# Local attention and composed feed-forward: row-tiled scores, four-byte composition, one-batch-ahead order

## What was changed

The keys are kept plainly, one column per position. Scores are 32-row matmuls: for each block four of them, each contracting one head group's 32 rows and writing to a PSUM bank of its own; the mask is written once per bank ahead of them. The composition reads its four-byte operands directly, one matmul per chunk; the splits go. All parts and inputs are requested at the start into memory that holds them all. The order is written out without loops: scores go one batch ahead, and chunks of the composition are put between stages. Values have two buffers. The first layer's output is written straight to where it is kept.

```diff
-    kx = sb("kx", [P, NQ, S + WIN])
+    kx = sb("kx", [P, S + WIN])
+SLOT_CHUNKS = ((1, 3), (1, 3), (1, 3), (0, 4), (1, 3), (1, 3), (1, 3), (0, 0))
...
     sync:
+        def load_part(i):
+            cs = slice(i * CB, (i + 1) * CB)
+            sp.dma_start(nar[:, cs, :], narrow_v[:, cs, :]).then_inc(nar_loaded[i], 16)
+            sp.dma_start(wid[:, cs, :], wide_v[:, cs, :]).then_inc(wid_loaded[i], 16)
+        load_part(0)
+        sp.dma_start(xr[:, :, :], x_v).then_inc(resid_loaded, 16)
+        sp.dma_start(xT[:, 2:B, HALO:HALO + S], xt[:, 2:B, :]).then_inc(xrest_loaded, 16)
+        sp.dma_start(ident[:, :], eye).then_inc(ident_loaded, 16)
+        for i in range(1, PARTS):
+            load_part(i)
...
     tensor:
         def scores(b):
-            pe.wait_ge(qk_placed, 8 * (b + 1))
-            for u in range(2):
-                for n in range(HALF):
-                    m = u * HALF + n
-                    o = scores_ps(u)[:, n // 2, (n % 2) * NQ * KW:(n % 2 + 1) * NQ * KW]
-                    kind = 0 if m == 0 else 2 if m == BLOCKS - 1 else 1
-                    pe.matmul(o, qx[:, m, :, :], kx[:, :, m * QB:m * QB + KW],
-                              start=True, stop=False)
-                    mm = pe.matmul(o, ident_bf[:, :], band_bf[:, kind, :, :], start=False, stop=True)
-                    if n % 2 == 1:
+            if b == 0:
+                pe.wait_ge(masks_made, 4)
+                pe.wait_ge(kx_cleared, 1)
+            else:
+                pe.wait_ge(shifted, 2 * b)
+            pe.wait_ge(qk_placed, (NQ + 1) * (b + 1))
+            for j in range(NQ):
+                r = slice(QB * j, QB * (j + 1))
+                pe.matmul(s_ps[:, j, :], pick_bf[r, :], band_bf[r, :, :], start=True, stop=False,
+                          skip_group_check=True)
+            for m in range(BLOCKS):
+                for j in range(NQ):
+                    r = slice(QB * j, QB * (j + 1))
+                    mm = pe.matmul(s_ps[:, j, m * KW:(m + 1) * KW], qx[r, m, :, :], kx[r, m * QB:m * QB + KW],
+                                   start=False, stop=(m == BLOCKS - 1), skip_group_check=True)
+                    if m == BLOCKS - 1 and j % 2 == 1:
                         mm.then_inc(scored, 1)
-        def compose(b, start=False, stop=False):
-            pe.wait_ge(wide_low[0], b + 1)
-            pe.wait_ge(wide_low[1], b + 1)
-            pe.wait_ge(narrow_low, b + 1)
-            for c in range(CB):
-                high = widh[:, bass.ds(b % 2, 1), c, :].rearrange("p a f -> p (a f)")
-                low = widl[:, bass.ds(b % 2, 1), c, :].rearrange("p a f -> p (a f)")
-                pe.matmul(w_ps, narh[:, c, :], high, start=(start and c == 0), stop=False, skip_group_check=True)
-                pe.matmul(w_ps, narh[:, c, :], low, start=False, stop=False, skip_group_check=True)
-                mm = pe.matmul(w_ps, narl[:, c, :], high,
-                               start=False, stop=(stop and c == CB - 1), skip_group_check=True)
-            mm.then_inc(composed, 1)
+        def compose(count):
+            for c in range(done_chunks[0], done_chunks[0] + count):
+                if c % CB == 0:
+                    pe.wait_ge(nar_scaled, c // CB + 1)
+                    pe.wait_ge(wid_loaded[c // CB], 16)
+                if c == CH:
+                    pe.wait_ge(w1_split, 1)
+                mm = pe.matmul(w_ps, nar[:, c, :], wid[:, c, :], start=(c % CH == 0), stop=(c % CH == CH - 1),
+                               skip_group_check=True)
+                if c % CH == CH - 1:
+                    mm.then_inc(composed, 1)
+            done_chunks[0] += count
...
+        scores(0)
+        project(1)
+        compose(FIRST_CHUNKS)
+        for b in range(B):
+            if b + 1 < B:
+                scores(b + 1)
+            if b >= 1:
+                project_out(b - 1)
+            if b >= 2:
+                turn_x1(b - 2)
+            compose(SLOT_CHUNKS[b][0])
+            if b + 1 < B:
+                values(b + 1)
+            else:
+                pe.wait_ge(shifted, 2 * B)
+                ff_in(0, 0)
+                ff_in(0, 1)
+            if b == 0:
+                pe.wait_ge(rowb_made, 1)
+            attend(b)
+            if b + 2 < B:
+                project(b + 2)
+            compose(SLOT_CHUNKS[b][1])
...
     scalar:
         def place_qk(b):
             act.wait_ge(qk_ready, 2 * (b + 1))
             for u in range(NQ):
                 act.activation(qx[:, :, u, :], q_ps.rearrange("p (m q) -> p m q", q=QB), ACT.Identity,
                                bias=bqm[:, u:u + 1],
                                scale=qm[:, u:u + 1]).then_inc(qk_placed, 1)
-            if isinstance(b, int) and b == 0:
-                return
-            for j in range(NQ):
-                r = slice(QB * j, QB * (j + 1))
-                act.activation(kx[r, j, HALO:HALO + S], k_ps(False)[r, :], ACT.Identity,
-                               bias=bqkv[r, 1:2]).then_inc(qk_placed, 1)
+            if b > 0:
+                act.activation(kx[:, HALO:HALO + S], k_ps(b), ACT.Identity,
+                               bias=bqkv[:, 1:2]).then_inc(qk_placed, 1)
-        def split_wide(b, n):
-            act.wait_ge(parts_loaded[1], 16 * (b + 1))
-            if not (isinstance(b, int) and b < 2):
-                act.wait_ge(composed, b - 1)
-            act.activation(wide(widh, b, n), wide_loaded(b, n), ACT.Copy).then_inc(wide_high[n], 1)
-        def split_narrow(b):
-            act.wait_ge(narrow_scaled, b + 1)
-            if not (isinstance(b, int) and b == 0):
-                act.wait_ge(composed, b)
-            act.activation(narh[:, :, :], narw[:, :, :], ACT.Copy).then_inc(narrow_high, 1)
...
+            exponentials(b, 0)
+            exponentials(b, 1)
+            if b == 3:
+                act.wait_ge(composed, 1)
+                act.activation(w1h[:, :], w_ps, ACT.Copy).then_inc(w1_copied, 1)
+            if b >= 2:
+                copy_x1T(b - 2)
+            if b + 1 < B:
+                place_v(b + 1)
+            if b + 2 < B:
+                place_qk(b + 2)
...
     vector:
-        def shift(b, u):
-            s4 = scores_ps(u).rearrange("p c (g k) -> p c g k", k=KW)
-            t3 = top[:, u, :].rearrange("p (c g) -> p c g", c=2)
-            for c in range(2):
-                dve.wait_ge(scored, 4 * b + 2 * u + c + 1)
-                dve.tensor_reduce(t3[:, c, :], s4[:, c, :, :], AX.X, ALU.max).then_inc(max_found, 1)
-            dve.wait_ge(max_found, 4 * b + 2 * u + 2)
-            dve.tensor_tensor(pr[:, u, :, 0:KW].rearrange("p (c g) k -> p c g k", c=2), s4,
-                              t3.unsqueeze(3).broadcast_to([P, 2, HALF * NQ // 2, KW]),
-                              ALU.subtract).then_inc(shifted, 1)
+        def shift(b):
+            for n in range(2):
+                s4 = s_ps[:, 2 * n:2 * n + 2, :].rearrange("p c (m k) -> p c m k", k=KW)
+                t3 = top[:, 2 * n:2 * n + 2, :]
+                dve.wait_ge(scored, 2 * b + n + 1)
+                dve.tensor_reduce(t3, s4, AX.X, ALU.max).then_inc(max_found, 1)
+                dve.wait_ge(max_found, 2 * b + n + 1)
+                dve.tensor_tensor(pr[:, 2 * n:2 * n + 2, :, 0:KW], s4,
+                                  t3.unsqueeze(3).broadcast_to([P, 2, BLOCKS, KW]),
+                                  ALU.subtract).then_inc(shifted, 1)
-        def split_wide(b):
-            dve.wait_ge(wide_high[0], b + 1)
-            dve.tensor_tensor(wide(widl, b, 0), wide_loaded(b, 0), wide(widh, b, 0),
-                              ALU.subtract).then_inc(wide_low[0], 1)
...
+            shift(b)
+            if b >= 1:
+                normalise(b - 1)
+            turn_p(b, 0)
+            if b >= 1:
+                add_residual(b - 1)
+            turn_p(b, 1)
+            if b >= 1:
+                moments(b - 1)
+            if b == 3:
+                dve.wait_ge(w1_copied, 1)
+                dve.tensor_tensor(w1l[:, :], w_ps, w1h[:, :], ALU.subtract).then_inc(w1_split, 1)
+            if b >= 2:
+                split_x1T(b - 2)
...
     gpsimd:
-        def scale_parts(b):
-            pool.wait_ge(parts_loaded[0], 16 * (b + 1))
-            if not (isinstance(b, int) and b == 0):
-                pool.wait_ge(narrow_low, b)
-            cs = bass.ds(b * CB, CB)
-            pool.tensor_tensor(narw[:, :, :], nar[:, cs, :],
-                               wcol[:, cs].unsqueeze(2).broadcast_to([P, CB, D]),
-                               ALU.mult).then_inc(narrow_scaled, 1)
-        def split_parts(b):
-            pool.wait_ge(wide_high[1], b + 1)
-            pool.tensor_tensor(wide(widl, b, 1), wide_loaded(b, 1), wide(widh, b, 1),
-                               ALU.subtract).then_inc(wide_low[1], 1)
-            pool.wait_ge(narrow_high, b + 1)
-            pool.tensor_tensor(narl[:, :, :], narw[:, :, :], narh[:, :, :], ALU.subtract).then_inc(narrow_low, 1)
```

(183 more changed lines are left out.)

438 lines of the change are left out of this document (170 added, 268 removed).

## The program it belongs to

```python
# x: (8, 256, 128); 16 heads of 8; a query sees keys at most 8 positions away
qkv = x @ w_qkv.T + b_qkv
scores = q @ k.T / sqrt(8) + sliding_mask          # |i - j| <= 8, else -inf
x = layernorm(x + (softmax(scores) @ v) @ w_out.T + b_out)
# composed weights: all 32 low-rank parts, rank 64
W1 = sum_k softmax(fc1_logits)[k] * fc1_A[k] @ fc1_B[k]     # 128 x 512
W2 = sum_k softmax(fc2_logits)[k] * fc2_A[k] @ fc2_B[k]     # 512 x 128
x = layernorm(x + gelu(x @ W1) @ W2)
```

## The kernel as it stood

| what | value |
|---|---|
| time, median of three runs | 136.53 us (134.29 to 138.29) |
| span of the profiled execution | 132.3 us |
| busy: PE, DVE, ACT, POOL | 116.8, 99.1, 90.3, 73.3 us |
| busy in 64 to 77 us (of 13.0): PE, DVE, ACT, POOL | 12.33, 11.39, 12.01, 10.10 us |
| mean granted TensorE clock | 0.981 of full speed |
| second batch's scores start | 22.94 us |
| one step of two neighbouring batches (L870) starts | 71.73 and 82.91 us |
| ACT copies into `widh`, `narh` (L557, x16, each 1053 ns; L564, x8, 632 ns) | about 22 us |
| POOL low halves (L851, L854) | 19.2 and 11.8 us |
| DVE per batch: maximum (L661) 4 x 546 ns, subtraction (L663) 2 x 957, transposes (L700) 3 x 875 | 6.7 us |
| DVE per batch: low half of the wide part (L689) | 1.2 us |

### One profiled run, no edit

One profiled execution on the slowest core, in us unless ns is written; L12 is line 12 of the kernel. 1 busy time (PEld: TensorE's weight loads), 2 busy tenths in 40 slices (PEclk: granted clock), 3 DMA queues, 4 the chain that ended last, 5 costly groups with the idle time before them and its releaser, 6 DMA issues.

```text
span 132.3 us, 5341 instructions
## 1 busy us (share of the span) xinstructions
PE 116.8 (88%) x2163; PEld 96.8 (73%) x2164; DVE 99.1 (75%) x232; ACT 90.3 (68%) x163; POOL 73.3 (55%) x91
## 2 busy tenths in 40 slices
PE   6984789979889999998998999999899999999940
PEld 2563558868768777886886888779688988999940
DVE  6528984887997899699999969969996425554581
ACT  4370899889899779959979995995757416151500
POOL 4203595877399398568738939875705363030341
PEclk9999779999999999999999999999999999999997
DMA  3579883947670164076039210000000000202022
GB/s 94 141 226 333 253 292 97 339 125 289 142 286 24 48 208 185 0 182 259 1 94 258 95 32 13 0 0 0 0 5 7 0 0 2 79 0 79 5 79 79
DMA packets 13713, 14.38 MB, mean 109 GB/s; under 512 B 1152, under 2 KB 9088, under 8 KB 13696
## 3 DMA queue, kind: packets, MB, share of 16 engines
q1 hardware_dynamic: 12832, 13.97, 33.7%
q10 hardware_dynamic: 864, 0.17, 0.7%
HBM read 13.09 MB, written 1.05 MB: 107 GB/s over the span
## 4 chain that ended last, share of the span: by engine, by line
PE 25%; issue 19%; POOL 19%; DMA 17%; ACT 8%; DVE 4%; SPq 3%; POOLq 2%; DVEq 0%; ACTq 0%
DMA wid<-in_wide 17%; POOL widl L851 7%; PE ps L456 5%; PE ps L392 3%; PE ps L394 3%; POOL x L870 3%; PE ps L393 3%; POOL x L867 3%; PE ps L491 3%; POOL narw L844 2%; ACT widh L557 2%; PE ps L383 1%; PE ps L381 1%; PE ps L382 1%; ACT qx L525 1%
## 5 line engine op out<-in xcount | busy, mean ns | idle before, releaser
L322 PE MATMUL ps<-kx,qx 128*128 128x192 f32 x128 | 29.0, 344 | 1.4 <-ACT qx L525 0.7
L322 PEld LDWEIGHTS ps<-kx,qx 128*128 128x128 f32 x128 | 19.4, 191 | 5.8 <-issue 1.3
L851 POOL TENSOR_TENSOR widl<-wid,widh (+1 forms) x8 | 19.2, 2395 | 6.0 <-ACT widh L557 5.3
L700 DVE STREAM_TRANSPOSE pT<-pr 128x512 f32<-128x512 f32 (+1 forms) x24 | 20.4, 875 | 1.3 <-ACT pr L545 1.0
L854 POOL TENSOR_TENSOR narl<-narw,narh 128x512 fp32r<-128x512 f32 x8 | 11.8, 1470 | 14.3 <-ACT narh L564 14.3
L557 ACT ACTIVATE widh<-wid 128x1024 fp32r<-128x1024 f32 (+1 forms) x16 | 16.8, 1053 | 4.0 <-DMA wid<-in_wide 3.9
L539 ACT ACTIVATE vx<-ps 32x288 f32<-32x288 f32 x32 | 13.5, 423 | 7.4 <-DVE cx L708 6.8
L525 ACT ACTIVATE qx<-ps,bqm,qm 128x256 f32<-128x256 f32 x32 | 15.4, 566 | 2.5 <-PE ps L301 2.5
L661 DVE TENSOR_REDUCE top<-ps 128x8 f32<-128x384 f32 x32 | 16.2, 546 | 0.5 <-PE ps L324 0.3
L324 PE MATMUL ps<-band_bf,ident_bf 128*128 128x192 bf16 x64 | 15.7, 246 | 0.0
L663 DVE TENSOR_TENSOR pr<-ps,top 128x768 f32<-128x768 f32 x16 | 15.3, 957 | 0.5
(11 more groups left out here) (87 smaller groups left out, 212.5 us busy)
## 6 DMA issues: line engine op xcount, KB each, us to landing
wid<-in_wide SPq DMA_DIRECT2D x8, 1024.0 KB, 6.3
nar<-in_narrow SPq DMA_DIRECT2D x8, 256.0 KB, 3.4
xT<-in_x_t SPq DMA_DIRECT2D x8, 128.0 KB, 3.5
out<-yo SPq DMA_DIRECT2D x3, 256.0 KB, 2.3
out<-yo SPq DMA_DIRECT2D x2, 128.0 KB, 1.8
wqkT<-in_w_qk_t SPq DMA_DIRECT2D x1, 128.0 KB, 2.1
band_f<-c_band SPq DMA_DIRECT2D x1, 72.0 KB, 2.6
wvT<-in_w_v_t SPq DMA_DIRECT2D x1, 64.0 KB, 2.6
```

Source lines behind the costliest of these rows:

```text
L322: pe.matmul(o, qx[:, m, :, :], kx[:, :, m * QB:m * QB + KW], start=True, stop=False)
L700: dve.transpose(pT[:, u, blocks, :, :, :].rearrange("p n j w q -> p (n j w q)"), pr[:, u, g, :].rearrange("p g k -> p (g k)")).then_inc(p_ ...
L851: pool.tensor_tensor(wide(widl, b, 1), wide_loaded(b, 1), wide(widh, b, 1), ALU.subtract).then_inc(wide_low[1], 1)
```

## Measured

Run time went up by 6.0%.

The changed kernel takes 142.66 us (141.45 to 143.18, four runs) against a median of 136.19 us (134.29 to 138.29) of before in the same comparison. Some executions of a kernel fall into a slower state, as two of those four of before did; over the others the ratio is 1.060, with a 95% interval of 1.053 to 1.066. It is slower. Its profiled execution took 142.66 us with a span of 140.9 us, 8.6 us more than the span before.

What follows compares the result with a forecast made beforehand. The prediction took TensorE to bound the batch stage, about 10.5 of 11.2 us per batch. It summed 136.5 - 5 (rounds) - 5 (start) - 1 (tail) to about 126 us, range 117 to 135.

Steps and rivals of the forecast that it cites:

- 5 us from shorter rounds: Batch stage: batches 11.2 us apart come down to a period of about 10.5, saving 5 us in seven batches.
- 5 us from an earlier start: Start: with everything requested up front and no split, the second batch's scores start earlier than 22.9 us, saving 5 us.
- 1 us from the tail: From the last attention on: the stretch stays TensorE's, and 1 us of waits goes.
- TensorE's work in a round, 10.3 us: Batch stage: TensorE fills 10.3 us per batch, with composition 0.7 us dearer and scores at 2.6 us instead of 3.5.
- a period of 10.5 us: Batch stage: batches follow each other about 10.5 us apart, with TensorE filling 10.3 us of that.
- The scores were put at 2.6 us: Scores of one batch on TensorE: 2.6 us taken on average, against 3.5 us before.
- a good case of 1.5: Scores: if four row tiles run side by side, 1.5 us per batch, and VectorE sets a period near 10 us.
- a bad one of 3.3: Scores: if loads of row tiles share one path, 3.3 us per batch with the masks, no gain.
- loads one after another were reckoned at 0.047: Scores: if loads of row tiles share one path, a load of 128 columns costs about 0.047 us.
- A chunk of the composition takes 0.86 us, as forecast: Composition on TensorE: a 512-column four-byte chunk takes 0.86 us instead of 0.69, adding 0.7 us per batch.
- The start was forecast at 17 to 18 us for the second batch's scores: Start: requests up front and no split bring the second batch's scores from 22.9 to 17 to 18 us.
- The end was taken as unchanged: From the last attention on: the tail stays TensorE's, with only 1 us of waits saved.

## Looking back

### Why the prediction was wrong

The forecast was 126 us, faster; measured were 142.7 us, 6% slower than before. It was the sum of three terms: 5 us from shorter rounds (the stretch from one batch's scores to the next one's), 5 us from an earlier start, and 1 us from the tail.

**The main cause, and the step that failed: TensorE ran out of code inside the attention, and the forecast had no term for it.** It took TensorE's work in a round, 10.3 us, and made a period of 10.5 us of it, so that 0.2 us were left for all waits. In the six rounds between the second and the last batch's scores there were 8.0 us of gaps, of 1.0 to 2.8 us, in which TensorE waited for nothing that the profile names. With a sixth, which did not reach the end, they make 8.9 us. Each goes with one 16 KB packet on the instruction queue; work resumes 2.1 to 2.7 us after the packet's start, while the instructions still held last 1.4 us or less; an attention goes through its 256 instructions in 1.5 us. When the small transfers are moved and everything comes earlier, five of the six gaps open at the same places in the code.

Two runs show the cause. With the attention in half as many instructions (half of its sum is left out) the gaps left it, and the kernel took 133.7 us, a ratio of 0.988 to before instead of 1.060, 9.7 us less. The attention itself is 2.4 us shorter by that (8 times 0.3), the rounds lost 6.2 us of gaps, and the start was 2.9 us earlier in the profiled execution because a transfer landed earlier. And in the old kernel, with TensorE's program written out, 98 tiny matmuls put at the start, which move the borders of the pieces of code and no work, brought gaps of 6.2 us into four attentions, and the time rose by 2.8 us. Written out without them, it fetched 17 packets and lost nothing (ratio 1.001). The Trainium skill, Runtime: NRT & Kernel Launch, section Instruction fetch mechanics, says that code comes in 16 KiB blocks of 256 instructions and that crossing a border is mostly hidden. The packets here have that size; hidden they were in the old order, and not in the new one.

Without its 8.0 us of gaps the changed kernel's span would be 132.9 us against 132.3 of before, about level; that is worked out, not measured, since no run took away the gaps alone. The old trace could not show them: it has 0.8 us of such waits inside the batches. Its attention was the same burst of instructions, but fetches fell elsewhere.

**The period itself was forecast well.** Without gaps the rounds are 10.4 us on average against the 10.5 forecast, and the six save the 5.0 us that seven were to save. In part this is luck, two errors that cancel. The scores were put at 2.6 us, between a good case of 1.5 and a bad one of 3.3, and take 2.0 us: 64 short passes of 32-row tiles, loads included, take 1.7 us, 0.027 us a pair, where loads one after another were reckoned at 0.047. But the first round lost 0.9 us in its two projections alone to a stretch of lower clock behind its gap. A chunk of the composition takes 0.86 us, as forecast. The undisturbed round is 10.0 us: TensorE is busy for 9.7 of them, and a ring of stages through TensorE, VectorE and ScalarE is as long. With chunks cut to 0.69 us that round stayed at 9.9 us, with a wait of 0.4 us for the keys, and the kernel's time fell by only 0.2%. With a chunk moved from beside ScalarE's work into the attention the round grew to 11.1 us and the kernel to 144.8 us, though the gaps shrank.

**The start was forecast at 17 to 18 us for the second batch's scores; it was 24.3 us, so that 1.4 us were lost and not 5 gained.** The argument was that requesting everything at once brings the first part sooner. It came later: the first wide part landed at 16.5 us against 13.6 before. SyncE was held for 10.9 us at the request of the inputs behind it, and asked for the second wide part at 18.2 us, against 14.1 us before. Two things came on top. The small output weights, which a product ahead of the first scores needs, landed only at 13.0 us; TensorE had idled 6.5 us, and its clock was at 1.2 GHz from about 12 to 22 us, so that the first scores took 3.5 us and not 1.9. In three other executions with the same order of transfers these weights landed at 9.8 to 11.9 us and the second scores started at 21.3 to 22.9 us, still 3 us and more late. With the weights moved to the front the second scores started at 19.9 us, with 6.2 us of waits for wide parts in their place, and the kernel gained under 1%: six rounds then took 2.7 us more, through later wide parts and one wait for code of 2.8 us, in the stretch to about 46 us in which the transfers were full. The same instruction had almost no gap in the changed kernel, where it came after the loads.

**The end was taken as unchanged.** From the last batch's scores to the end of its attention it is 14.9 us against 10.8: with scores a batch ahead, one more stage stands between them, and the chain runs through VectorE for almost all of 97.6 to 108.1 us. Nothing was reckoned for it, and of the 1 us of waits in the tail nothing went. The account of the span: start +1.4, six rounds -5.0 without gaps and +8.0 by gaps, last stage +4.1, tail +0.1, together +8.6 us.

### What to carry to other kernels

Where a stage is a burst of hundreds of short TensorE instructions, count them beside the time they take and look at where the packets of the instruction queue fall; a stretch named "issue" inside such a burst, with a packet just ahead of it, points to code arriving late. Here fewer, wider matmuls took such gaps away; a long matmul put into the burst made them smaller and lengthened the ring of stages by more. That a kernel shows no such gaps says nothing about the next version of it, whose borders lie elsewhere. When work is taken off an engine, follow one whole round from stage to stage across the engines before taking the fullest engine's sum for the period, the last batch's stages included. And look in the trace when transfers are requested: a program that asks for everything at once may have its first part later, behind and beside the others.

### What the runs showed of the hardware

- At the six gaps TensorE went on 2.1 to 2.7 us after the start of a 16 KB packet of code. Attention uses 256 instructions in 1.5 us. 98 tiny matmuls at the start, in place of three of the warm-up, cost the old kernel, written out, 2.8 us.
- While the transfers were full, packets of code started from 0.2 us after TensorE ran dry to 0.8 us before, at four gaps of the changed kernel and of the one with the small transfers moved; after the loads, at eight gaps of the same two, 1.1 to 1.4 us before.
- 32-row tiles that write to four banks of PSUM: 64 passes of 48 columns, with 64 weight loads of 128 columns, in 1.7 us, 0.027 us a pair. An attention pair in column tiles took 0.012 us.
- A 64 KB transfer of weights, requested sixth on its queue with a part of 1.25 MB right behind it, took 9.9, 8.8, 7.4 and 6.7 us to land in four executions of the new order, and 3.8 us in the old one, where less was requested behind it. Moved to second place it took 2.9 us.
- SyncE's request of a 768 KB input, with over 2 MB in front of it on the queue, took 10.9 us in the trace; the requests of the parts behind it took 0.4 to 2.6 us each.
